# Adjacency row sums on ScalarE instead of VectorE, in a two-layer graph network with residual norms

### What is the reference?

```python
# first layer: radial filter of the edge lengths, 20 gaussians -> 128 -> 128
f_ij = jnp.exp(coeff * diff * diff)                 # diff = d_ij - offsets
rcut = 0.5 * (jnp.cos(d_ij * (math.pi / CUTOFF)) + 1.0) * (d_ij < CUTOFF)
y = x @ w_in2f
W = (ssp(f_ij @ fw1 + fb1) @ fw2 + fb2) * rcut[..., None]   # ssp = softplus - log 2
agg = jnp.einsum('bjf,bijf->bif', y, W)
x = layernorm(x + ssp(agg @ ow1 + ob1) @ ow2 + ob2)
# second layer
n_neighbors = adj_mat.sum(axis=-1, keepdims=True)
norm_adj = adj_mat / n_neighbors
agg = jnp.einsum('bnm,bmf->bnf', norm_adj, node_mat)
out = jnp.einsum('bnf,of->bno', agg, W) + b
x = layernorm(x + jnp.where(out >= 0, out, 0.01 * out))
```

### Which lines change?

In the steady steps (u up to 32) the sum over 128 x 2 x 128 on VectorE is left out. In its place ScalarE runs `act_rowsum`, a function that the kernel has for its general branch: two activations (Identity, 128 x 128 each) whose accumulator gives the row sum and whose other output is scrap. They stand between E and the square roots of the norms. The last steps (`late_step`) keep VectorE's sum. `ns_ready` is raised by the second activation, and a wait keeps `ns` until its reciprocal has been read.

```diff
+            def row_sums(n):
+                landed(act, loadD, n)
+                after(act, s["rn_ready"], n - 1)
+                act_rowsum(act, s, n, n % RING)
 ...
                 if on(u - 1):
                     hidden_exp(u - 1)
+                if on(n1):
+                    row_sums(n1)
                 if on(n1) or on(n2):
                     after(act, s["out_ready"], n2 - 1)
                     act_rstd(act, s, norms + 1, 0 if on(n1) else 1, 2 if on(n2) else 1)
 ...
                 if on(b2):
                     times_y(b2, 0)
-                if on(n1):
-                    v_sums(v, n1)
                 if on(a):
                     select(a)
```

### Where does the old version spend its time?

How to read it: one execution, slowest core, us unless ns; L and a number is a source line. 1 busy time by engine, 2 the same in 40 slices (tenths; PEclk the granted TensorE clock), 3 DMA queues, 4 the chain that set the end, 5 groups by cost and what they waited for, 6 DMA issues and landing times.

```text
span 382.7 us, 10882 instructions
## 1 busy us (share of the span) xinstructions
PE 361.3 (94%) x3036; PEld 328.7 (86%) x3036; DVE 351.9 (92%) x1688; ACT 320.5 (84%) x689; POOL 287.9 (75%) x675
## 2 busy tenths in 40 slices
PE   4779999999999999999999999999999999999980
PEld 2558999999999999999899999999899999999860
DVE  6758899999999999999999999999999999997855
ACT  3378898999999999898999989999998998988751
POOL 0577768888888888888788888888877898887221
PEclk9999999999999999999999999999999999999997
DMA  6021112222212212212212122222212121100001
GB/s 200 19 62 49 54 42 71 70 57 71 69 48 67 60 53 71 70 58 71 66 46 69 47 68 69 67 62 69 63 52 61 52 70 45 31 27 30 15 15 41
DMA packets 23531, 22.27 MB, mean 58 GB/s; under 512 B 2608, under 2 KB 23344, under 8 KB 23472
## 3 DMA queue, kind: packets, MB, share of 16 engines
q1 hardware_dynamic: 23472, 21.58, 18.9%
HBM read 17.38 MB, written 4.19 MB: 56 GB/s over the span
## 4 chain that ended last, share of the span: by engine, by line
PE 85%; DVE 6%; ACT 4%; issue 2%; DMA 1%; ACTq 1%; SPq 0%; DVEq 0%
PE AG L1114 25%; PE H L1114 24%; PE Wb L1114 23%; PE M L1114 11%; PE M L1225 3%; DVE st L675 1%; DMA packed<-in_weights 1%; ACT S L517 1%; DVE U L700 1%; ACT E L513 1%; ACTq L446 1%; ACT X L452 0%; DVE OH L348 0%; ACT VB L546 0%; DVE mv L680 0%
## 5 line engine op out<-in xcount | busy, mean ns | idle before, releaser
L1114 PEld LDWEIGHTS Wb<-packed,S 128*128 128x128 f32 x768 | 94.1, 193 | 16.9 <-issue 16.9
L348 POOL TENSOR_SCALAR OH<-KEY,SV,RC 128x128 f32<-128x128 f32 x128 | 107.3, 848 | 0.0
L1114 PE MATMUL AG<-OH,P 128*128 128x128 f32 x768 | 106.4, 275 | 0.0
L1114 PE MATMUL Wb<-packed,S 128*128 128x128 f32 x768 | 105.5, 281 | 0.0
L1114 PEld LDWEIGHTS AG<-OH,P 128*128 128x128 f32 x768 | 96.2, 192 | 0.0
L492 ACT COPY Wb<-rows 128x512 f32<-128x512 f32 x96 | 56.3, 587 | 15.7 <-DVE P L789 15.6
L789 DVE TENSOR_TENSOR P<-Wb,YT 128x512 f32<-128x512 f32 x96 | 64.7, 674 | 5.1 <-PE Wb L1114 4.9
L348 DVE TENSOR_SCALAR OH<-KEY,SV,RC 128x128 f32<-128x128 f32 x192 | 54.8, 338 | 0.0
L513 ACT ACTIVATE E<-H,packed 128x1536 f32<-128x1536 f32 x32 | 49.2, 1536 | 2.1 <-PE H L1114 2.0
L517 ACT ACTIVATE S<-E 128x1536 f32<-128x1536 f32 x32 | 47.5, 1486 | 0.0
L370 POOL TENSOR_TENSOR Z<-V,X 128x256 f32<-128x256 f32 x31 | 22.5, 727 | 27.6 <-DVE V L706 27.6
(11 more groups left out here) (135 smaller groups left out, 864.7 us busy)
## 6 DMA issues: line engine op xcount, KB each, us to landing
ADJ<-in_adjT SPq DMA_DIRECT2D x32, 128.0 KB, 2.1
XT<-in_xT SPq DMA_DIRECT2D x32, 128.0 KB, 2.1
X<-in_x SPq DMA_DIRECT2D x32, 128.0 KB, 2.1
ADN<-in_adj SPq DMA_DIRECT2D x32, 128.0 KB, 2.2
result<-OUT SPq DMA_DIRECT2D x32, 128.0 KB, 1.7
packed<-in_weights SPq DMA_DIRECT2D x1, 256.0 KB, 3.0
rows<-in_biases SPq DMA_DIRECT2D x1, 192.0 KB, 4.0
packed<-in_weights SPq DMA_DIRECT2D x1, 140.0 KB, 2.8
```

The costliest lines, as they stand in the source:

```text
L348: return eng.tensor_scalar(into, keys, value, w, ALU.is_equal, ALU.mult)
L1114: return nc.tensor.matmul(o, w, m, start=start, stop=stop, skip_group_check=skip)
```

### What were the times without the change?

| | before |
|---|---|
| time, median of 3 | 383.0 us (382.84 to 384.54) |
| profiled execution, its own time | 384.5 us |
| its span | 382.7 us |
| mean granted TensorE clock | 0.993 |
| TensorE (PE) busy | 361.3 us, 94% |
| VectorE (DVE) busy | 351.9 us, 92% |
| ScalarE (ACT) busy | 320.5 us, 84% |
| GpSimd (POOL) busy | 287.9 us, 75% |
| chain that ended last | PE 85%, DVE 6%, ACT 4%, issue 2% |

### What did the forecast say?

TensorE was taken to set the pace; X1 0.35 to 0.5 us later, less mean slack 0.17, costs 0.2 to 0.35 us a step, 6 to 10 us over 29 steps: 383.0 + 8 = 391 us, range 384 to 396.

### Faster or slower?

New time over old: 1.0122, so slower.

| | before | after |
|---|---|---|
| time, median of 6 | 382.9 us | 388.1 us |
| ratio after / before, 95% interval | | 1.0122 (1.0095 to 1.0148) |
| span of the profiled execution | 382.7 us | 386.4 us |
| TensorE / VectorE / ScalarE busy | 361.3 / 351.9 / 320.5 us | 363.7 / 347.9 / 334.4 us |
| mean step (start of E, 24 steps apart, divided by 24) | 10.81 us | 10.94 us |

The change makes the kernel slower by 1.2%. The forecast was 391 us, slower, within 384 to 396.

What follows compares the result with a forecast made beforehand.

Steps and rivals of the forecast that it cites:

- VectorE's relief would not pay: Dropping VectorE's 0.41 us sum makes the moments earlier, but ScalarE's wait for them behind E was only 0.30 us.
- TensorE sets the pace: In the steady steps TensorE bounds the kernel: 85% of the chain, second-aggregation matmuls 11.05 us apart.
- The size of the added work: Two activations and two accumulator reads on ScalarE directly behind E, estimated at 0.65 to 0.82 us a step.
- The slack before X1's reader: Spare time between X1's end and the TensorE matmuls reading it: 0 to 0.34 us, mean 0.17.
- The way to the other side: Earlier VectorE work brings forward the product ahead of E by 0.2 to 0.3 us; TensorE stays full, about 382.5 us.

### Why was the prediction right?

**The cause.** The time goes up because the two passes stand on the way from E to X1, where ScalarE's order lies on the ring that sets the step (X1, TensorE's output rows, VectorE's product, ScalarE's E, and X1 again). The first logarithm of the norms used to start 0.30 us after E ended, when VectorE's moments came; behind the passes it starts 0.48 us after. The rest of the ring is unchanged (10.78 us a step in the trace of before, 10.94 after, by sections), so X1 is later by nearly all of that 0.18, and TensorE waits for it in every step looked at (21 of 21, the weight load 0.05 us behind the end of X1). Of the 0.13 us by which the mean step grew, 0.09 is the longer wait at X1's weight load (it starts 0.24 us after the load ahead of it, 0.15 before), and 0.02 the one at the input rows. With the same two passes moved to a place where ScalarE had been waiting for VectorE's product, the kernel took 378.5 us instead of 388.1, which settles that it is their place and not their amount.

**That VectorE's relief would not pay: right in its effect, but not because the sum was worth little.** The prediction said the sum's removal could give back at most ScalarE's wait of 0.30 us for the moments. With the sum left out and nothing in its place the logarithm started 0.33 us sooner after E, and the kernel took 379.9 us against 384.3, a step shorter by 0.15 to 0.18 us: the sum was on the path. With VectorE's sum kept beside the two passes the time was 388.1, as without it: behind the passes its removal is worth nothing. From the bare 10.63 us of no sums at all, VectorE's sum costs 0.18 us a step and the two passes 0.31 (10.94); the change exchanges one for the other, 0.13 us in 29 steps, 3.8 us. On one chip the kernel with the passes took 3.8 us more than the kernel before as well (388.1 against 384.3); the first pair of medians shows 5.2.

**That TensorE sets the pace: not quite.** With no sums, or with the passes moved, X1 ended a median 0.22 us ahead of its weight load and the step was 10.61 to 10.63 us. So the kernel before, at 10.81, was already held back by ScalarE: at the input rows (the matmuls that bring the next pair's rows in, 22 of 23 steps), and at X1 in some steps.

**The size of the added work: too large.** Estimated were 0.65 to 0.82 us a step. The two passes with their accumulator reads took 0.59 us from the first start to the start of the logarithm (190.84 to 191.43), and 0.11 of that lay under the end of E's record. So X1 was later by 0.18 us, not by 0.35 to 0.5.

**The slack before X1's reader: too large as well.** A slack of 0 to 0.34 us, mean 0.17, was read from the start of four matmuls in the chain, 193.95 us. Their weight load starts at 193.68, 0.07 us after X1 ended, against 0.05 in the kernel after, where it is a wait. There was almost no slack. The two errors went against each other: 0.18 us of delay less about 0.02 of slack is 0.16, and the mean step grew by 0.13, since the kernel before had some longer steps of its own (10.81 on the mean, 10.78 in the step shown). Predicted were 0.2 to 0.35 us a step and 8 us; it was 0.13 and, by the medians, 5.2. The mechanism and the direction were right; that the size came out this near is partly luck.

**The way to the other side** was that earlier work on VectorE would bring the product ahead of E forward. It did not: from the end of the output rows to the start of the product it took 1.58 us before (185.95 to 187.53) and 1.57 after (186.60 to 188.17). The product stands ahead of the place where the sum was.

**What stays open.** Why the sum alone costs 0.15 to 0.18 us a step is read from traces and has no run of its own. Without the sum every section of the ring keeps its length but two, on the mean of 21 steps: the logarithm starts 0.03 us before E's end in place of 0.30 behind it, and X1 is 0.24 us ahead of its load in place of 0.08. That points to the moments, which the sum delays. VectorE was also busy for 245.7 of 250 us in the steady stretch before and 241.3 without the sum, and no run changes the one without the other; with the sum and both passes it was busy for 244.7 at the same step as with the passes alone, 239.8. One pass of the two costs 0.10 us a step against none, though TensorE then hardly waits for X1, whose load starts 0.12 us after the load ahead of it in both. On the mean the load of the input rows starts 0.17 us after the load ahead of it in place of 0.12, and that of the rank matmuls, which follow ScalarE's copy of those rows, 0.26 in place of 0.21. What each of these waits would give back by itself was not tried.

### What carries over to other kernels?

An engine's in-order queue has places that are paid for and places that are not: look for an instruction that waits for another engine, and put added work in front of it, not behind the long operation whose result is wanted next. Here the two passes behind E took the kernel from 379.9 us with no sums at all to 388.1; in front of the wait for VectorE's product it took 378.5. The wait to look at is the one that is left when the added work is not there, 0.56 us here and not the 0.38 of the slower kernel. And read the slack of a matmul from the start of its weight load, not from the matmul's piece in the chain: before, X1 ended at 193.61, the load that needs it started at 193.68 and the piece at 193.95.

### What did the runs show of the hardware?

An activation of 128 x 128 that writes its accumulator out is two instructions: 0.30 us, and a read of the accumulator of 0.19 us that starts 0.20 us after the activation did. The next activation starts 0.09 us after the read, so a pair takes 0.29 us when one follows another (190.84, 191.13, 191.43). The Trainium skill, "ScalarE: Activation LUTs", section "What ACT_TABLE_LOAD costs", gives 186 ns + 0.833 ns a column for an activation with immediate scale and bias, which is 293 ns for 128 columns, and an overlap of about 93 ns between neighbours; the trace agrees, with a mean of 298 ns for these activations, and with 0.87 us for two neighbouring activations of 482 ns each (X1), an overlap of 0.09. The overlap of 0.10 us between an activation and the read of its own accumulator is read from this trace.
